# Layer 0 pipeline of a gated state-space and MoE stack: norms and the rounding of 1 + e on ScalarE, low halves from PSUM, W2 transform spread over all steps

## What was changed

Four things. (1) The eight normalizations of a batch entry (`norm_z`, `norm_x`) go from VectorE to ScalarE, as scale and bias of one pass. (2) (1 + e) - 1 goes from VectorE (layer 0's delta) and GpSimd (layer 1's delta) to ScalarE: `round_one`; VectorE keeps three passes of its chain in place of five ahead of the product. (3) The low halves `lo_x` are taken from PSUM rather than from a copy in SBUF. (4) The eight Hadamard tiles of a batch entry go from steps 11, 21, 25 to 28, 30 and 31 to steps 1, 11, 14, 17, 21, 25, 28 and 31, and the DMA queue's order follows.

```diff
+    HAD_STEPS = (1, 11, 14, 17, 21, 25, 28, 31)
 # DMA queue
+        def next_had(i):
+            if i + 1 != 16 and i + 1 < 32:
+                load_had(i + 1)
+            store_had(i)
+            if i + 1 == 16:
+                load_had(16)
...
             load_dtw(j1)
+            next_had(8 * b)
...
             store_u1(b)
+            next_had(8 * b + 1)
             store_bc1(b)
-            load_had(8 * b + 1)
-            store_had(8 * b)
+            next_had(8 * b + 2)
             store_d1(b, 0)
+            next_had(8 * b + 3)
...
+            next_had(8 * b + 5)
             if more:
-                for c in range(5, NCH):
+                for c in range(1, 4):
                     load_c(b + 1, c)
+            next_had(8 * b + 6)
+            if more:
+                for c in range(4, NCH):
+                    load_c(b + 1, c)
+            next_had(8 * b + 7)
 # TensorE
         def turn_x(b, t):
-            bk = spare(("x", b, t), xf_done, TT * b + t + 1)
+            bk = spare(("x", b, t), xlo_done, TT * b + t + 1)
...
-                hadamard(8 * b)                    # s == 11, and 21, 25, 26, 27, 28, 30, 31
+            if s in HAD_STEPS:
+                hadamard(8 * b + HAD_STEPS.index(s))
 # ScalarE
+        def round_one(j, h):
+            act.wait_ge(relu_added, 2 * j + h + 1)
+            ins = A(flat(rv), flat(ev), ACT.Identity, bias=onec[:, 0:1])
+            if j % 2:
+                own.link(ins)
+                ins = A(flat(rv), flat(rv), ACT.Identity, bias=minus[:, 0:1])
+            ins.then_inc(round_done, 1)
+        def norm_z(b, t):
+            if t == 0:
+                act.wait_ge(inv0, b + 1)
+            if t >= 2:
+                act.wait_ge(zt_done, ET * b + t - 1)
+            elif b >= 2:
+                act.wait_ge(xt_done, TT * (b - 2) + t + 3)
+            A(ztmp[:, t % 2, :], x_of(b, t), ACT.Identity, bias=shiftz[:, t:t + 1], scale=rstdz[:, t:t + 1]).then_inc(zn_done, 1)
+        def norm_x(b, t):    # the same with shift, rstd, inv1, xn_done
...
-                act.wait_ge(xlo_done, n)           # in copy_x
+            if s == 4:
+                round_one(2 * b, 1)
+            if s == 7:
+                norm_z(b, 0)
+                norm_z(b, 1)
+            if s == 9:
+                norm_z(b, 2)
+                norm_z(b, 3)
+            if s == 11 and b:
+                norm_x(b - 1, 0)
             if s == 12:
                 copy_xd(j1)
-                hadamard_hi(8 * b)
+                if b:
+                    norm_x(b - 1, 1)
+            if s == 17:
+                round_one(j1, 0)
+            if s == 18 and b:
+                norm_x(b - 1, 2)
+                norm_x(b - 1, 3)
+            if s == 23:
+                round_one(j1, 1)
+                if more:
+                    copy_xd(j0)
+            if s == 28 and more:
+                round_one(j0, 0)
+            if s - 1 in HAD_STEPS:
+                hadamard_hi(8 * b + HAD_STEPS.index(s - 1))
+            if s == 0 and b:
+                hadamard_hi(8 * b - 1)
 # VectorE
         def chain_a(j, h):
-            own.link(V.tensor_tensor(to, to, flat(rv), ALU.add))
-            own.link(V.tensor_scalar(flat(rv), flat(ev), 1.0, 1.0, ALU.add, ALU.subtract))
-            own.link(V.tensor_tensor(flat(rv), flat(ev), flat(rv), ALU.subtract))
+            V.tensor_tensor(to, to, flat(rv), ALU.add).then_inc(relu_added, 1)
         def chain_b(j, h):
-            own.link(V.tensor_tensor(to, to, flat(rv), ALU.add))
+            dve.wait_ge(round_done, 2 * j + h + 1)
+            own.link(V.scalar_tensor_tensor(out=flat(rv), in0=flat(rv), scalar=-1.0, in1=flat(ev), op0=ALU.add, op1=ALU.subtract))
+            own.link(V.tensor_tensor(to, to, flat(rv), ALU.subtract))
             V.tensor_tensor(flat(ev), to, flat(ring[:, j % 3, 2 * h:2 * h + 2, :]), ALU.mult).then_inc(chain_done, 1)
         def invert0(b):
             own.link(V.reciprocal(rstdz, rstdz))
+            V.scalar_tensor_tensor(out=shiftz, in0=mvz[:, :, 0], scalar=-1.0, in1=rstdz, op0=ALU.mult, op1=ALU.mult).then_inc(inv0, 1)
         def lo_x(b, t):
             dve.wait_ge(xf_done, n + 1)
-            V.tensor_tensor(xTs[:, 1, :, o], xTf[:, :, :], xTs[:, 0, :, o], ALU.subtract).then_inc(xlo_done, 1)
+            turned = use_bank[("x", b, t)][:, :].rearrange("p (k t) -> p k t", k=KD)
+            V.tensor_tensor(xTs[:, 1, :, o], turned, xTs[:, 0, :, o], ALU.subtract).then_inc(xlo_done, 1)
 # GpSimd
         def delta1_a(j, h):
-            own.link(G.tensor_tensor(flat(lv), flat(lv), flat(rv), ALU.add))
-            own.link(G.tensor_scalar(flat(rv), flat(ev), 1.0, 1.0, ALU.add, ALU.subtract))
-        def delta1_b():
+            G.tensor_tensor(flat(lv), flat(lv), flat(rv), ALU.add).then_inc(relu_added, 1)
+        def delta1_b(j, h):
+            gp.wait_ge(round_done, 2 * j + h + 1)
```

More of the change, by code:

```diff
@@ L118, in build @@
     onec = sb("onec", [P, 1])
+    minus = sb("minus", [P, 1])
     v = lambda src, o, size, pat, /, **k: src[:, o:o + size].rearrange(pat, **k)
@@ L159, in build @@
     same8 = pool[:, 15248:15256]
+    shift, shiftz = pool[:, 15256:15260], pool[:, 15260:15264]
     y1s = yt[:, 0, :]
@@ L189, in build @@
     in_done, tap0_done, conv_done, u_done = (sem(n) for n in ("in_done", "tap0_done", "conv_done", "u_done"))
-    xp_done, xd_done, dt_done, abs_done, sp_done, chain_done = (sem(n) for n in ("xp_done", "xd_done", "dt_done", "abs_done", "sp_done", "chain_done"))
+    xp_done, xd_done, dt_done, abs_done, sp_done = (sem(n) for n in ("xp_done", "xd_done", "dt_done", "abs_done", "sp_done"))
+    relu_added, round_done, chain_done = (sem(n) for n in ("relu_added", "round_done", "chain_done"))
     bt_done, bt_copied, diag_done, qt_done, qT_ready = (sem(n) for n in ("bt_done", "bt_copied", "diag_done", "qt_done", "qT_ready"))
@@ L200, in build @@
     x_in = [sem(f"x_in{b}") for b in range(NB)]
-    stats0, std0, stats1, std1 = (sem(n) for n in ("stats0", "std0", "stats1", "std1"))
+    stats0, std0, inv0, stats1, std1, inv1 = (sem(n) for n in ("stats0", "std0", "inv0", "stats1", "std1", "inv1"))
     zn_done, zt_done, zT_ready = sem("zn_done"), sem("zt_done"), sem("zT_ready")
@@ L399, in _ @@
                 load_dtw(j0)
-            load_had(8 * b + 2)
-            store_had(8 * b + 1)
+            next_had(8 * b + 4)
             if more:
@@ L405, in _ @@
             store_d1(b, 1)
-            load_had(8 * b + 3)
-            store_had(8 * b + 2)
             if more:
@@ L706, in beside @@
                     turn_x(b - 1, 2)
-                hadamard(8 * b + 1)
             if s == 22:
@@ L720, in beside @@
                 dt_proj(j0, 1)
[L721 to L726, removed]
+            if s == 25 and b:
+                logits(b - 1, 3)
             if s == 29 and more:
@@ L729, in beside @@
                 turn_q(b + 1, 1)
-            if s in (30, 31):
-                hadamard(8 * b + s - 24)
+            if s in HAD_STEPS:
+                hadamard(8 * b + HAD_STEPS.index(s))
         pe.wait_ge(dma_par, 16 * 6)
@@ L960, in soft_out @@
             A(dst, flat(ev), ACT.Ln, bias=onec[:, 0:1]).then_inc(sp_done, 1)
+        def round_one(j, h):
[14 more added lines that the diff above has]
+        def norm_x(b, t):
+            if t == 0:
+                act.wait_ge(inv1, b + 1)
+            if t >= 2:
+                act.wait_ge(xt_done, TT * b + t - 1)
+            elif b + 1 < NB:
+                act.wait_ge(zt_done, ET * (b + 1) + t + 3)
+            else:
+                act.wait_ge(xt_done, TT * (b - 1) + t + 3)
+            A(ztmp[:, t % 2, :], x_of(b, t), ACT.Identity, bias=shift[:, t:t + 1], scale=rstd[:, t:t + 1]).then_inc(xn_done, 1)
         def copy_q(b, et):
@@ L1051, in beside @@
                     copy_x(b - 1, 2)
-                hadamard_hi(8 * b + 1)
-            if s == 23 and more:
-                copy_xd(j0)
+            if s == 23:
+                round_one(j1, 1)
+                if more:
+                    copy_xd(j0)
             if s == 24:
@@ L1061, in beside @@
                 soft_in(j0, 0)
[L1062 to L1067, removed]
+            if s == 26 and more:
+                soft_out(j0, 0)
+            if s == 28 and more:
+                round_one(j0, 0)
             if s == 30 and more:
@@ L1071, in beside @@
                 std_of(stats0, b + 2, rstdz, mvz, std0)
-            if s == 31:
-                hadamard_hi(8 * b + 6)
-                hadamard_hi(8 * b + 7)
+            if s - 1 in HAD_STEPS:
+                hadamard_hi(8 * b + HAD_STEPS.index(s - 1))
+            if s == 0 and b:
+                hadamard_hi(8 * b - 1)
         for et in range(ET):
@@ L1082, in _ @@
         soft_out(0, 0)
+        round_one(0, 0)
         std_of(stats0, 1, rstdz, mvz, std0)
@@ L1092, in _ @@
             beside(m // (ET * NCH), m % (ET * NCH))
+        hadamard_hi(31)
         std_of(stats1, NB, rstd[:, :], mv, std1)
+        norm_x(NB - 1, 0)
```

(45 more changed lines are left out.)

## What the kernel has to compute

```python
# x [4, 512, 512], ctx [4, 512, 256]
x = x + tanh(g_xattn[0]) * ssm0(ctx, layernorm(x))          # layer 0
x = x + tanh(g_ffn[0])   * moe_top2(layernorm(x))           # 8 experts, 2 chosen by summed logits
x = x + tanh(g_xattn[1]) * ssm1(ctx, layernorm(x))          # layer 1
x = x + tanh(g_ffn[1])   * (fwht(silu(h @ W1.T) * (h @ W3.T)) @ W2.T)   # h = layernorm(x)

def ssm(hidden, z):
    u = silu(conv4(in_proj_w @ hidden) + conv_b)             # 512 channels, 512 steps
    dt_lo, B, C = split(x_proj_w @ u)                        # 16, 16, 16 rows
    delta = softplus(dt_proj_w @ dt_lo + dt_b)
    state = state * exp(delta * A) + (delta * u) * B         # 16 states a channel, over time
    y = sum_n(state * C) + D * u
    return y * silu(z)
```

## Baseline

| | before |
|---|---|
| time, median of 3 | 2224.03 us (2220.18 to 2227.36) |
| the profiled execution: its time, its span | 2227.76 us, 2226.0 us |
| busy, share of the span | TensorE 88%, VectorE 74%, ScalarE 45%, GpSimd 23% |
| scans of phase 1 (L1319) | 128, first start 64.5 us, last start 755.2 us |
| ScalarE pass over 128x1024 (L951) | 1,054 ns |
| ScalarE copy of 128x512 out of PSUM (L917) | 590 ns |
| VectorE pass over 128x512 that reads PSUM (L1310) | 673 ns |
| sixteen matmuls of L636, as one piece of the timeline | 1.95 us at most places, 3.66 us at 446 us, behind a wait of 3.71 us |

### Profiler output for the unedited kernel

One profiled execution on the slowest core, in us unless ns is written; L12 is line 12 of the kernel. 1 busy time (PEld: TensorE's weight loads), 2 busy tenths in 40 slices (PEclk: granted clock), 3 DMA queues, 4 the chain that ended last, 5 costly groups with the idle time before them and its releaser, 6 DMA issues.

```text
span 2226.0 us, 26438 instructions
## 1 busy us (share of the span) xinstructions
PE 1948.7 (88%) x10514; PEld 1179.1 (53%) x10514; DVE 1650.8 (74%) x1368; ACT 1005.1 (45%) x1372; POOL 520.5 (23%) x214
## 2 busy tenths in 40 slices
PE   3788888888789659998999899989974999999999
PEld 1676776676678535554545455545543444444444
DVE  2877877876798569999999999999986544433333
ACT  3466566565456235554545454545533333222222
POOL 1578567657648401001000000000000000000000
PEclk7898889998889879999999999999985999999999
DMA  4113213311401281114214311421112012121111
GB/s 130 46 43 106 96 32 117 119 47 61 152 20 30 81 325 53 53 68 192 70 54 157 142 53 53 170 90 52 53 56 99 26 57 75 57 95 58 57 56 38
DMA packets 92574, 185.69 MB, mean 83 GB/s; under 512 B 10994, under 2 KB 27634, under 8 KB 88370
## 3 DMA queue, kind: packets, MB, share of 16 engines
q1 hardware_dynamic: 92466, 184.20, 23.8%
HBM read 152.32 MB, written 31.85 MB: 83 GB/s over the span
## 4 chain that ended last, share of the span: by engine, by line
DVE 43%; PE 37%; issue 7%; ACT 6%; POOL 4%; DMA 2%; SPq 1%; DVEq 0%; ACTq 0%; POOLq 0%
PE ps L764 24%; DVE st L1499 12%; DVE st L1514 6%; DVE st L1505 6%; DVE st L1319 4%; PE ps L636 4%; DVE pool L1239 3%; DVE pool L1533 2%; PE ps L656 2%; DVE x_sb L1541 2%; POOL st L1691 2%; DVE pool L1520 2%; PE ps L567 1%; ACT pool L1135 1%; PE ps L575 1%
## 5 line engine op out<-in xcount | busy, mean ns | idle before, releaser
L764 PE MATMUL ps<-pool 128*128 128x512 f16 x3840 | 848.9, 380 | 49.4 <-DVE x_sb L1541 21.8
L764 PEld LDWEIGHTS ps<-pool 128*128 128x128 f16 x3840 | 374.5, 98 | 496.7 <-DVE x_sb L1541 31.0
L1319 DVE TENSOR_TENSOR_SCAN st<-dA,ps 128x1024 f32<-128x1024 f32 x128 | 290.8, 2279 | 131.5 <-PE ps L656 114.7
L1691 POOL TENSOR_TENSOR st<-st,bc 128x1024 f32<-128x1024 f32 x128 | 316.6, 2479 | 240.0 <-DVE st L1319 239.2
L636 PE MATMUL ps<-bc,x_sb 128*128 128x128 f32 x2048 | 289.1, 301 | 48.1 <-DVE st L1319 46.7
L636 PEld LDWEIGHTS ps<-bc,x_sb 128*128 128x128 f32 x2048 | 276.2, 215 | 91.9 <-issue 61.2
L1499 DVE TENSOR_TENSOR_SCAN st<-dA,st 128x2048 f32<-128x2048 f32 x64 | 283.5, 4430 | 1.6
L1103 ACT ACTIVATE dA<-pt,negA 128x511 f32<-128x511 f32 x256 | 161.8, 709 | 194.6 <-DVE st L1499 182.0
L1001 ACT ACTIVATE dA<-x_sb,negA 128x511 f32<-128x511 f32 x256 | 169.2, 714 | 167.0 <-DVE st L1319 166.6
L1729 POOL TENSOR_TENSOR pt<-pt 128x512 f32<-128x512 f32 x16 | 49.4, 3085 | 763.9 <-DMA pt<-prep 763.9
L1646 DVE SCALAR_TENSOR_TENSOR pool<-ps,bc 128x512 f32<-128x512 f32 x64 | 44.2, 691 | 188.2 <-ACT bc L1206 188.2
(11 more groups left out here) (139 smaller groups left out, 2036.6 us busy)
## 6 DMA issues: line engine op xcount, KB each, us to landing
pool<-in_w SPq DMA_DIRECT2D x33, 1024.0 KB, 5.4
bc<-bc SPq DMA_DIRECT2D x32, 1024.0 KB, 10.4
bc<-bc SPq DMA_DIRECT2D x32, 512.0 KB, 5.5
pool<-in_W1T SPq DMA_DIRECT2D x9, 1024.0 KB, 7.2
bc<-in_W3T SPq DMA_DIRECT2D x9, 1024.0 KB, 9.5
pt<-prep SPq DMA_DIRECT2D x16, 512.0 KB, 6.4
pool<-w2h SPq DMA_DIRECT2D x16, 512.0 KB, 4.9
pool<-in_inw SPq DMA_DIRECT2D x8, 512.0 KB, 4.1
```

The lines of the kernel that those rows point to most:

```text
L764: ins = mm(out, wt[a], tok[b], start=(first and m == 0), stop=(last_k and m == 2))
L1319: V.tensor_tensor_scan(flat(h0[:, m % NH]), flat(dA0[:, m % ND]), ps[:, o:o + 2 * L], 0.0, ALU.mult, ALU.add).then_inc(scan_done, 1)
L1691: G.tensor_tensor(h0[:, m % NH, :, :], h0[:, m % NH, :, :], cb0[:, NS * c:NS * c + NS, :], ALU.mult).then_inc(c_done, 1)
```

## Timing with the edit

Change in run time: +0.98%.

The changed kernel takes 2246.04 us (median of 4, 2243.35 to 2246.19) beside 2223.43 us for the kernel before: a ratio of 1.0098, 95% interval 1.008 to 1.0116. It is slower by 22.6 us. The profiled execution's span is 2244.3 us, beside 2226.0. All of these 18.3 us lie in phase 1: the last scan starts 710.8 us after the first one, where it was 690.7.

A forecast was written before the change was run, and what follows sets the result against it. Phase 1's 128 steps were taken as bound by TensorE and VectorE taking turns, neither filling them. Terms 28 + 12 - 8 = 32 us less gave 2192 us, 2163 to 2216 in 8 of 10 cases.

The forecast's parts named there:

- a saving of 7 us of VectorE's work: VectorE in phase 1: low halves fall from 1.1 us to about 0.7 us each, 7 us in all.
- two engines take turns: Phase 1: no engine fills the steps; in 270 to 480 us TensorE is busy 84%, VectorE 80%.
- 28 us from VectorE's relief: Phase 1: about 70 us of work leaves VectorE; 40% of it counted as path, 28 us less.
- 8 us for delays on ScalarE and at the tile of step 1: Phase 1: ScalarE's in-order waits for GpSimd, and a step 1 tile's load behind C's loads, cost 8 us.
- Some 4 us lost at step 23 in three batch entries: ScalarE, step 23: waiting for GpSimd's add delays copy_xd, and so TensorE's turn_b, by perhaps 4 us in three entries.
- ScalarE's added work: ScalarE, phase 1: 32 norms at about 0.65 us, 24 rounding passes at about 1.05, 46 us in all, mostly hidden.
- 12 us from spreading the W2 tiles: Phase 1, second transform's tiles: spread out, TensorE's 24.4 us and ScalarE's 52.0 us of waits nearly vanish; 12 us counted.
- The strongest way to the other side: Phase 1: ScalarE's new cross-engine waits hold decays and copies, about 5 us in some ten places; about 2240 us; slower 0.08.

## Afterwards

### Why the prediction was wrong

Forecast were 2192 us and a faster kernel; the kernel took 2246.04 us and was slower than the 2223.43 us of before. The main cause is one term with the wrong sign. The prediction took the low halves from PSUM as a saving of 7 us of VectorE's work, of which its sum counted 40%, 2.8 us. The work did shrink by that much, from 17.9 to 10.7 us. But the same lines of the diff moved the release of `turn_x`'s PSUM bank from ScalarE's copy to VectorE's low half behind the next scan, in the place traced 6.6 us later (294.35 and 300.98 us), and the prediction gave this no time at all. TensorE's next use of the bank waited, and the scans behind it. With this part alone undone (low halves from the SBUF copy, the bank freed by ScalarE's copy) the kernel took 2197.15 us, so it cost 48.9 us; done alone on the kernel before, it cost 41.2 us (2265.38 beside 2224.18 us); and with the data read from SBUF but the bank still held, the changed kernel took 2248.92 us. Where the low half was done one step earlier, ahead of TensorE's next use of that bank, the time was 2198.36 us. So the hold is the cause, and how long it lasts against the next use decides its price.

The 22.6 us lost add up from the runs: 26.0 us won by the norms and the rounding on ScalarE, 40.3 us lost by the held bank, and some 8.3 us more lost where the W2 tiles are spread as well; at which step the last of these arises stays open. The tiles' spread alone gave nothing.

Point by point:

- **That two engines take turns, and neither fills the steps.** Right, and it carried the missed term into both engines. TensorE waited 41.1 us for low halves, and VectorE's logits copies waited 61.2 us for TensorE in place of 17.0.
- **28 us from VectorE's relief, less 8 us for delays on ScalarE and at the tile of step 1: 20 us.** Low. Without the low halves' share the relief is 25 us, and the sum 17. With the norms and the rounding on ScalarE alone, the kernel took 2197.47 us beside 2223.44: 26.0 us less. The two terms were not measured apart. (VectorE's chain had four passes ahead of the product, not five, and lost one.)
- **Some 4 us lost at step 23 in three batch entries, where `copy_xd` now stands behind a wait for GpSimd.** Seen once, one step later. In batch entry 0, with the norms and the rounding on ScalarE alone, TensorE's `turn_b` waited 1.51 us for `copy_xd`, and from scan 24 to scan 25 it took 6.0 us in place of 3.2. In entries 1 and 2 that step took 3.6 us both times, and from scan 23 to scan 24 the three entries took 6.4, 10.8 and 11.1 us before and 6.4, 10.4 and 11.5 us then. ScalarE's added work was 51.9 us in place of 46: a norm takes 0.80 us there, not 0.65, and a rounding pass 1.14 to 1.15, not 1.05. What the added work cost by itself was not measured. The wait in batch entry 0, in the timeline of the kernel with the norms and the rounding alone:

```profile
179.71 0.39 PE L597 MATMUL ps<-ident,pool 16*128 16x16 f32 x4 [1.51 <-ACT pool L933]
```

- **12 us from spreading the W2 tiles.** Wrong: nothing. With the norms, the rounding and the spread, but without the held bank, the kernel took 2197.15 us, and 2197.47 without the spread. The waits did go, as forecast: ScalarE's for the stores were 7.7 us and TensorE's for the second pass's tiles 3.8 us, beside 46.5 and 22.0 us without the spread. But what was won in the last batch entry was lost in the first two. By the starts of the scans, the four batch entries took 163.4, 175.3, 185.8 and 140.9 us with the tiles spread, and 154.9, 171.9, 186.4 and 149.8 without (the last one to its last scan). One place where it is lost, 3.9 us, shows below: a tile now stands where VectorE's taps still hold its bank.
- **The strongest way to the other side, some 2240 us through ScalarE's new waits.** The size was near by luck; the mechanism was not that one. Scans waited 18.1 us for ScalarE's decays, 14.5 before, and with ScalarE's new work and waits alone the kernel was 26.0 us faster.

The place in the first batch entry, in the timeline of the changed kernel without the held bank. The tile's matmul (L630) at step 17 takes the bank of the first `in_proj` of step 15, which is free after VectorE's taps (L1296):

```profile
147.04 4.26 DVE L1296 SCALAR_TENSOR_TENSOR pool<-ps,par,pool 128x511 f32<-128x511 f32 x6
...
150.70 2.08 PE L630 MATMUL ps<-dA,pool 128*128 128x512 f32 x2 [3.33 <-DVE pool L1296]
151.22 2.28 DVE L1360 TENSOR_TENSOR_SCAN st<-dA,ps 128x1024 f32<-128x1024 f32 x1
152.57 3.62 PE L644 MATMUL ps<-bc,x_sb 128*128 128x128 f32 x16
...
157.31 2.29 DVE L1360 TENSOR_TENSOR_SCAN st<-dA,ps 128x1024 f32<-128x1024 f32 x1 [3.82 <-PE ps L664]
```

It holds the state matmuls (L644) behind it, which also run slowly after the pause. VectorE then waits 3.82 us for TensorE before the next scan, number 19: from scan 18 to scan 19 this entry takes 6.1 us; with the tiles where they were, 2.2.

### What to carry to other kernels

When an edit changes which event frees a buffer, list the next user of that buffer in queue order, and compare the two moments; do this for every changed wait of a diff before its saved work is counted. With two banks in turn, the user to look at is the one after next. Here the saved work was 7 us of VectorE's and the later release cost 41 to 49 us. If the later release can't be avoided, move the releasing instruction ahead of the next user's place: here one step earlier on VectorE turned 2246.04 us into 2198.36.

### What the runs showed of the hardware

In these traces, VectorE instructions that start while GpSimd works on SBUF tensors are of two kinds. Some end a fixed time after GpSimd's instruction has ended. In the kernel before, GpSimd's product runs from 394.07 to 397.32 us; VectorE's product (L1258), started at 395.14, ends at 398.41, 1.09 us after it. Seven of the eight instructions of this line start beside GpSimd, and all seven end 1.08 or 1.09 us after it; the eighth, with nothing beside it, took 1.23 us. The product ahead of it (L1257) started 0.16 us before GpSimd's, and took 1.20 us; there GpSimd's took 3.25 us, where 2.36 us is its median:

```profile
393.91 1.20 DVE L1257 TENSOR_TENSOR x_sb<-x_sb,pt 128x1024 f32<-128x1024 f32 x1
...
394.07 3.25 POOL L1691 TENSOR_TENSOR st<-st,bc 128x1024 f32<-128x1024 f32 x1 [3.48 <-DVE st L1319]
...
395.14 3.27 DVE L1258 TENSOR_TENSOR pt<-x_sb,pool 128x1024 f32<-128x1024 f32 x1
```

The shortest, median and longest time of one instruction tell the kinds apart (kernel before, ns):

```profile
L1285 DVE TENSOR_SCALAR yt<-x_sb,pool x16: 523/1578/2595, 106.8 to 657.3; 128x512 f32<-128x512 f32 x16
```

```profile
L1252 DVE TENSOR_SCALAR pt<-pt x8: 693/2720/2734, 54.5 to 623.8; 128x1024 f32<-128x1024 f32 x8
```

```profile
L1310 DVE SCALAR_TENSOR_TENSOR dA<-ps,dA x16: 657/666/692, 481.8 to 763.6; 128x512 f16<-128x512 f32 x16
```

The z norm (L1285) and the rounding (L1252), one tensor from SBUF to SBUF, stretch from 0.52 to 2.60 us and from 0.69 to 2.73; an instruction that takes one of its two tensors from PSUM (L1310) doesn't stretch at all, nor does the scan, whose second tensor is in PSUM too (2.25 to 2.29 us). By the shortest times of each line, some 40 of the 62.6 us that left VectorE with the norms and the rounding were this waiting, not work (an estimate: 40 instructions at 0.52 or 0.69 us would be 22 us). Part of it came back in others: the gates, with two tensors in SBUF, took 36.5 us after the change, 28.2 before. A tiny instruction pays in full: the new shift of 128x4 elements (L1334), with two small SBUF tensors, took 2.28 us as its median, where the product beside it in the same place (L1333, one tensor, 128x4) took 0.19:

```profile
L1334 DVE SCALAR_TENSOR_TENSOR pool<-mv,rstd x4: 163/2284/2287, 275.3 to 786.3; 128x4 f32<-128x4 f32 x4
```

The Trainium skill, page "GPSIMD Engine Reference", section "Key points", says that GpSimd shares its SBUF interfaces with VectorE and contends with VectorE instructions that have two SBUF inputs or run in a two-port mode. By that rule, the traces agree: the products and the 128x4 shift have two SBUF inputs and stretch, and those with a tensor in PSUM keep their 0.66 to 0.69 us. That the norm and the rounding run in such a mode isn't shown here by itself; only that they stretch.

TensorE's clock followed its pauses. From 303 to 307 us, behind the 4.09 us wait, the granted clock after the change was 0.50, the lower of its two levels, 1.2 GHz; from 298 to 310 us, with the wait, it was 0.72 in the mean. At the same steps with the low half one step earlier, where TensorE had no pause, it was 1.00, the upper level, 2.4 GHz. The sixteen matmuls of L644 took 3.79 us behind the pause, and 2.05 us in that kernel.

```profile
303.00:307.00 4.00, 4.00 (x19) 3.97 (x19) 0.00 (x0) 3.85 (x6) 0.00 (x0) 0.50 0.00 0
298.00:310.00 12.00, 8.97 (x41) 6.98 (x42) 4.23 (x5) 6.95 (x10) 2.34 (x1) 0.72 0.00 0
```

```profile
292.00:303.00 11.00, 11.00 (x82) 9.25 (x81) 8.48 (x7) 7.53 (x12) 4.41 (x2) 1.00 0.36 121
```
